# Start of a graph-network kernel on TensorE: source of the warming products, order of the square's first products, and the bank of one transpose

### What does this kernel compute?

```python
h = jnp.einsum('bnd,ed->bne', x, fc_in_w) + fc_in_b
alph = jax.nn.sigmoid(alpha_train)[:, None]
w_eff = w * jnp.clip(d, 0.0, 1.0) @ w.T
def euler_step(h, _):                       # 8 times, dt = 1/8
    ax = jnp.einsum('nm,bmd->bnd', adj_mx, h)
    f = alph * 0.5 * (ax - h) + h @ w_eff - h + x0
    return (h + dt * f, None)
...
x = _layernorm(x + h)                       # first layer
...
x = _layernorm(x + _L1_gnn_ref(x, adj, ...))  # second layer
```

### What was edited?

The tile of ones that a later product uses is written as VectorE's first instruction, and the eight warming products multiply this tile by itself, all before the transpose of `alpha` and `d` where four stood behind GpSimd's constants and an identity copy; the four behind the transpose stay, so twelve are issued in place of eight. `w` is transposed into bank 7, where it was bank 0. The square's products of tile 0 are reordered: for each of its four outputs the two that need only the high part of `m1_0` are issued first, behind ScalarE's read, and then the one that needs the low part, behind VectorE's.

```diff
-    PLAN = ([("rows1", 7), ("m1_0", 1), ("wt", 0)] + ...
+    PLAN = ([("rows1", 7), ("m1_0", 1), ("wt", 7)] + ...
...
-        ident16_ready = sem("ident16_ready")
+        ones16_ready = sem("ones16_ready")
...
+            dve.memset(scaled_ones[:], G_SCALE).then_inc(ones16_ready, 1)
             dve.wait_ge(consts_ready, CONSTS)
-            dve.tensor_copy(ident16[:], ident[:]).then_inc(ident16_ready, 1)
+            dve.tensor_copy(ident16[:], ident[:])
...
             dve.tensor_scalar(scaled_ident[:], ident[:], G_SCALE, None, ALU.mult)
-            dve.memset(scaled_ones[:], G_SCALE)
...
                 for _ in range(count):
-                    pe.matmul(room(name), ident16[:], ident16[:].unsqueeze(1).broadcast_to((P, T, P)),
+                    pe.matmul(room(name), scaled_ones[:], scaled_ones[:].unsqueeze(1).broadcast_to((P, T, P)),
                               start=True, stop=True)
...
+            pe.wait_ge(ones16_ready, 1)
+            warm("m2_1", 8)
             pe.wait_ge(consts_ready, CONSTS)
-            pe.wait_ge(ident16_ready, 1)
-            warm("m2_1", 4)
             pe.wait_ge(alpha_loaded, 32)
             columns("rows1", rows1, T + 1)
             warm("m2_1", 4)
...
                 if m == 0:
+                    free("wt")
                     pe.wait_ge(w_loaded, 16)
                     pe.transpose(room("wt", D), w_sb, ident[:]).then_inc(matmuls_done, 1)

             for k in range(T):
                 pe.wait_ge(l_lo, k + 1)
+                if k == 0:
+
+                    pe.wait_ge(act_read, act_nth["m1_0"])
+                    for m in range(T):
+                        free(f"m2_{m}")
+                        for h in range(2):
+                            pe.matmul(room(f"m2_{m}"), l_split[:, h, 0, m * P:(m + 1) * P], m_pow[:, 0, 0, 0, :],
+                                      start=(h == 0), stop=False)
                 pe.wait_ge(bank_read, U[f"m1_{k}"] + 1)
                 for m in range(T):
                     if k == 0:
-                        free(f"m2_{m}")
+                        pe.matmul(room(f"m2_{m}"), l_split[:, 0, 0, m * P:(m + 1) * P], m_pow[:, 0, 1, 0, :],
+                                  start=False, stop=False)
+                        continue
                     mm = power(f"m2_{m}", m, k, 1)
```

More of the change, by code:

```diff
@@ L59, in resnorm_kernel @@
     assert D == P and GB * P == N == 512 and K3 * K3 == COEFS and T == 4
-    PLAN = ([("rows1", 7), ("m1_0", 1), ("wt", 0)] + [(f"m1_{t}", 1 + t) for t in range(1, T)] + [("r", 7), ("pow0", 2), ("pow1", 3)]
+    PLAN = ([("rows1", 7), ("m1_0", 1), ("wt", 7)] + [(f"m1_{t}", 1 + t) for t in range(1, T)] + [("r", 7), ("pow0", 2), ("pow1", 3)]
             + list(zip([f"m2_{t}" for t in range(T)], (0, 5, 6, 1)))
```

### What does the profiler show before the change?

How to read it: one execution, slowest core, us unless ns; L and a number is a source line. 1 busy time by engine, 2 the same in 40 slices (tenths; PEclk the granted TensorE clock), 3 DMA queues, 4 the chain that set the end, 5 groups by cost and what they waited for, 6 DMA issues and landing times.

```text
span 416.3 us, 9843 instructions
## 1 busy us (share of the span) xinstructions
PE 402.7 (97%) x3830; PEld 301.8 (73%) x3830; DVE 313.4 (75%) x805; ACT 212.5 (51%) x421; POOL 161.2 (39%) x162
## 2 busy tenths in 40 slices
PE   7999999999999999999999999999999998999992
PEld 5555549999558999974899998468999963444671
DVE  5886887999696676795776588597668777478884
ACT  4453554634783331259634032882332277896385
POOL 1006746372652722155364222644522261000374
PEclk9999999999999999999999999999999999999997
DMA  5330000003063000211600003080000004700067
GB/s 178 96 69 2 1 0 3 2 2 102 1 134 72 2 2 2 72 34 50 151 0 0 0 0 101 0 200 2 0 0 0 1 1 194 311 0 0 2 197 207
DMA packets 35913, 22.79 MB, mean 55 GB/s; under 512 B 17311, under 2 KB 34350, under 8 KB 34862
## 3 DMA queue, kind: packets, MB, share of 16 engines
q1 hardware_dynamic: 35460, 22.23, 18.8%
q10 hardware_dynamic: 426, 0.20, 0.2%
HBM read 9.84 MB, written 8.39 MB: 44 GB/s over the span
## 4 chain that ended last, share of the span: by engine, by line
PE 94%; ACT 3%; DVE 1%; POOL 1%; issue 0%; POOLq 0%; ACTq 0%
PE banks L1428 23%; PE banks L1429 23%; PE banks L1430 23%; PE banks L1828 7%; PE banks L1782 7%; PE banks L1787 3%; PE banks L1842 2%; ACT feats L867 1%; PE banks L1834 1%; ACT z_all L821 1%; PE banks L1440 1%; PE banks L1476 1%; PE banks L1814 1%; PE banks L1855 0%; PE banks L1530 0%; PE banks L1539 0%
## 5 line engine op out<-in xcount | busy, mean ns | idle before, releaser
L1428 PE MATMUL banks<-coef,feats 128*128 128x128 f16 x576 | 97.1, 219 | 0.0
L1429 PE MATMUL banks<-coef,feats 128*128 128x128 f16 x576 | 97.1, 219 | 0.0
L1430 PE MATMUL banks<-coef,feats 128*128 128x128 f16 x576 | 97.1, 219 | 0.0
L587 POOL TENSOR_TENSOR s_x<-s,s_x 128x512 f16<-128x512 f32 x24 | 31.2, 1300 | 73.4 <-ACT s_x L773 50.2
L1428 PEld LDWEIGHTS banks<-coef,feats 128*128 128x128 f16 x576 | 56.4, 98 | 0.2
L1429 PEld LDWEIGHTS banks<-coef,feats 128*128 128x128 f16 x576 | 56.4, 98 | 0.1
L1430 PEld LDWEIGHTS banks<-coef,feats 128*128 128x128 f16 x576 | 56.4, 98 | 0.0
L1132 DVE SCALAR_TENSOR_TENSOR s<-banks,s 128x512 f32<-128x512 f32 x64 | 42.1, 687 | 7.6 <-PE banks L1430 6.2
L806 ACT ACTIVATE s<-s,shift,rstd 128x128 f32<-128x128 f32 x64 | 27.8, 482 | 38.7 <-POOL shift L558 38.6
L605 POOL TENSOR_TENSOR feats<-x_all,feats 128x512 f16<-128x512 f32 x24 | 27.6, 1159 | 30.7 <-ACT feats L759 30.3
L1132 DVE SCALAR_TENSOR_TENSOR x_all<-banks,x_all 128x512 f32<-128x512 f32 x42 | 27.7, 689 | 13.2 <-PE banks L1430 12.5
(11 more groups left out here) (272 smaller groups left out, 1076.5 us busy)
## 6 DMA issues: line engine op xcount, KB each, us to landing
s<-in_x SPq DMA_DIRECT2D x16, 256.0 KB, 3.7
x_kept<-s_x SPq DMA_DIRECT2D x4, 1024.0 KB, 4.5
x_all<-x_kept SPq DMA_DIRECT2D x4, 1024.0 KB, 8.5
out<-feats SPq DMA_DIRECT2D x15, 256.0 KB, 2.8
z_all<-in_adj SPq DMA_DIRECT2D x4, 256.0 KB, 3.6
z_all<-in_L_gnn_W SPq DMA_DIRECT2D x2, 128.0 KB, 3.7
out<-feats ACTq DMA_DIRECT2D x1, 128.0 KB, 3.1
out<-feats SPq DMA_DIRECT2D x1, 128.0 KB, 3.5
```

Source lines behind the costliest of these rows:

```text
L587: pool.tensor_tensor(split_block(q, 1), blocks[q], split_block(q, 0), ALU.subtract).then_inc(b_lo, 1)
L1428: pe.matmul(dst, sta[0], mov[0], start=first, stop=False)
L1429: pe.matmul(dst, sta[0], mov[1], start=False, stop=False)
L1430: return pe.matmul(dst, sta[1], mov[0], start=False, stop=last)
```

### How long did it take before?

| | |
|---|---|
| median of 3 runs | 417.67 us (417.57 to 417.72) |
| the profiled execution's own time | 418.39 us |
| its span | 416.3 us |
| TensorE (PE) busy | 402.7 us, 97% |
| VectorE (DVE) busy | 313.4 us, 75% |
| ScalarE (ACT) busy | 212.5 us, 51% |
| GpSimd (POOL) busy | 161.2 us, 39% |
| chain that ended last, by engine | PE 94%, ACT 3%, DVE 1%, POOL 1% |

### What did the forecast say?

TensorE, 97% busy, was taken to bound the kernel. From 417.67 us the prediction took off 0.7 us for the wait before the square and 0.9 to 1.8 us for the clock: 415.8 us, range 414.9 to 417.2 us.

### What happened to the run time?

New time over old: 0.9972, so close to no change.

| | before | after |
|---|---|---|
| median of 11 runs | 417.51 us (416.83 to 417.77) | 416.3 us (415.8 to 434.93) |
| the profiled execution's own time | 418.39 us | 416.07 us |
| its span | 416.3 us | 414.0 us |
| TensorE busy | 402.7 us, 97% | 402.2 us, 97% |

The changed kernel takes 0.9972 of the time of before, with a 95% interval of 0.9961 to 0.9983: 1.2 us less, clear of noise.

The account below looks back on a forecast made before the run.

Parts of the forecast that it names:

- the wait ahead of the square: Before the square's first product: TensorE stands 0.73 us until bank 0 is free of `w`; the change saves 0.7 us.
- the clock: At the kernel's start: products from near 1.0 us bring TensorE's faster rate forward, 0.9 us less, up to about 1.8 us.
- TensorE bounds the kernel, so what starts early reaches the end: Whole kernel: TensorE is 97% busy with 94% of the chain, so an earlier start reaches the end if others keep up.
- the sum's upper end: At the kernel's start: a rise to the faster rate during the warming products would give about 1.8 us.
- The transpose of `alpha` and `d` loses little by standing behind eight products: At the start: eight products from 1.0 us end near 4.4 us, and the transpose stood at 4.24 us before.
- The way to slower: VectorE's first instruction not much before 2 us delays the transpose 1.9 us, giving 418.9 us; chance slower by over 0.2% 0.06.

### Why the time fell by 1.2 us and not by 1.9 us

The main cause of the gain is the wait ahead of the square: TensorE stood until VectorE had read the transposed `w` out of bank 0 and the low part of the first tile out of its own, which from start to start cost 0.90 us. With the bank and the order of the products changed and nothing else, the kernel took 416.44 us and, in a second series, 416.58 us, against 417.73 and 417.53 us before. That is 0.95 to 1.3 us, most or all of the 1.2 us that the whole change brings. The warming products alone brought 0.5 us (417.22 us, ratio 0.9988, interval 0.9976 to 1.0), and on top of the other edits 0.3 us (416.28 against 416.58 us); each of these two differences is at the edge of what the runs can part from nothing.

The prediction was 415.8 us with a range of 414.9 to 417.2 us; 416.3 us lies inside, 0.5 us above. That it came so close is in part luck: of the prediction's two terms the wait ahead of the square was taken too small and the clock too large, and the two errors offset each other. Point by point:

- *TensorE bounds the kernel, so what starts early reaches the end.* It did. In six of the eight profiles, of four kernels, the span is the start of the square's first product plus 404.3 to 404.4 us (416.3 - 11.91 before, 414.0 - 9.62 after). Products near 355 us are still 2.3 us early, as the square is.
- *The wait before the square is worth 0.7 us.* The mechanism was right and the size too small: 0.90 us by start times. From the first of the last four f32 products to the square it was 1.35 us before and 0.45 us with the edit. The 0.73 us in the idle column begins at a modelled end, and the following product may start before it. With early warming and `w` in bank 7, but the products in the old order, it was 0.89 us, so the bank took about 0.45 us off and the high parts in front as much again.
- *The faster clock is worth 0.9 to 1.8 us.* This is the step that failed: 0.3 to 0.5 us was measured. The term was taken from one execution of the kernel before, and that one met the faster rate (products of 512 columns 0.22 us apart in place of 0.42 us) late. Its twenty f32 products took 3.60 us; an unchanged kernel in another execution needed 2.40 us for them, and two executions with the same warming products 3.03 and 2.47 us. The late one took 418.39 us, where all but one of 57 timed executions of the unchanged kernel took less, down to 416.72 us. So an execution of before often had much of this gain by chance already. The early products did not fix the moment either: over the eight profiles the last four f32 products ahead of the square begin at 9.17, 9.44, 9.44 and 9.51 us with early warming, and at 9.11, 9.36, 9.99 and 10.56 us without. The means, 9.39 and 9.76 us, lie 0.37 us apart, which agrees with the times: in these few profiles early warming took off the late starts and did not bring earlier ones. Even the best pair, 10.56 against 9.17 us, is 1.39 us and not the 1.8 us of the sum's upper end, as the f32 products then waited 0.33 us for VectorE's write of their input.
- *The transpose of `alpha` and `d` loses little by standing behind eight products.* It was 4.24 us before, and 4.34 us in one profile of the changed kernel, where the faster rate came while the eight products ahead of it ran. In the three other profiles with early warming the rate came later and it was 4.57 us; the f32 products then began at 6.13 to 6.27 us, no earlier than the 6.12 us of before, though at the faster rate. This is a second reason for the small clock term.
- *The way to slower, by a late first instruction of VectorE,* did not come about: its write of the tile began at 0.82 us and TensorE's first product at 1.04 us.

On the clock, the Trainium skill, "TensorE: Matmul & The Clock Gate", Part 1, says that the array runs at the lower rate by default until activity releases it, and that the moment is "run-variable". The traces agree: each begins with 512-column products 0.42 us apart, and the twenty f32 products took 2.40, 2.47, 3.03 and 3.60 us in four executions with the warming products of before. On the bank, "PSUM — Partial Sum Buffer" of the Trainium skill, in its summary of rules for kernel authors, advises that TensorE be given a different bank while another engine reads one. Both kernels hold TensorE back by a wait until a bank has been read; what the runs show beyond that is the price of the wait, about 0.45 us for the bank of `w`.

What stays open: the moment of the faster rate was never set by an experiment, only met, and why it differs between executions is not shown. No kernel without warming products was tried, and the earlier start, the tile of ones and the four added products were never changed one by one. The 0.3 us between the whole change and the bank and order alone lies within overlapping intervals.

### What carries over to other kernels?

A gain that hangs on when TensorE's clock rises should not be read from one profile: compare that profile's own time with the spread of the timed runs, and if it stands at the slow edge, part of the gain is already in the median. Price a wait from start to start of the products on either side of it, since the idle column begins at a modelled end and was short by 0.17 us here (0.73 against 0.90 us). A bank that two engines hand over early in a chain bound by TensorE is worth a look on its own: here one number in the plan and the order of twelve products brought 0.95 us of the 1.25 us that the whole change brought in the same series.

### What was not expected of the hardware?

The granted clock reads 1.00 in every window of the first microseconds, while 512-column products start 0.42 us apart and later 0.22 us apart, which are the levels of 1.2 and 2.4 GHz (512 columns divided by that time): in these records the rate has to be read from the products. The faster rate came near 8.5 us in one execution of the kernel before and near 6 us in another, with the instructions up to there at the same times within 0.05 us.
